# The order in which TensorE takes the chunks of a tile, and its waits for them, in a two-layer graph kernel

**Trace summary.** How to read it: one execution, slowest core, us unless ns; L and a number is a source line. 1 busy time by engine, 2 the same in 40 slices (tenths; PEclk the granted TensorE clock), 3 DMA queues, 4 the chain that set the end, 5 groups by cost and what they waited for, 6 DMA issues and landing times. The chain is left out here.

```text
span 2554.2 us, 39691 instructions
## 1 busy us (share of the span) xinstructions
PE 2273.5 (89%) x8463; PEld 1462.1 (57%) x8464; DVE 1541.1 (60%) x2581; ACT 862.0 (34%) x1476; POOL 1609.7 (63%) x1731
## 2 busy tenths in 40 slices
PE   3999989998989999899996499999999898999975
PEld 2666656665656666688886354454445444444455
DVE  5666656665555566533337576666666665666668
ACT  2343333333333333455546322222222222222236
POOL 6777777777777777100002577777777777777733
PEclk9999999999999999999997699999999999999986
DMA  7778778777877788342327777777777777777788
GB/s 260 237 241 245 243 234 243 230 243 237 242 237 240 241 240 246 108 123 91 96 64 213 248 221 219 218 216 215 215 216 214 221 215 217 214 216 219 213 213 278
DMA packets 167928, 545.45 MB, mean 214 GB/s; under 512 B 31379, under 2 KB 35306, under 8 KB 163122
## 3 DMA queue, kind: packets, MB, share of 16 engines
q0 software_dynamic: 125120, 410.09, 54.9%
q1 hardware_dynamic: 17608, 78.33, 10.1%
q10 hardware_dynamic: 25144, 56.48, 6.3%
HBM read 493.18 MB, written 51.60 MB: 213 GB/s over the span
## 5 line engine op out<-in xcount | busy, mean ns | idle before, releaser
L873 PE MATMUL psum<-ring,select 128*125 x2400 | 1217.8, 607 | 30.4 <-SPq L549 26.4
L592 POOL DMA_INDIRECT ring<-x_in,src_t x782 | 780.1, 998 | 245.6 <-issue 226.0
L592 POOL DMA_INDIRECT ring<-x_d,src_t x782 | 770.5, 985 | 250.1 <-issue 222.1
L912 PE MATMUL psum<-sumsT,w_hi 128*128 128x500 f32 x1248 | 686.2, 566 | 107.9 <-DVE h3T L723 54.1
L692 DVE TENSOR_TENSOR rows_lo<-ring,rows_hi 128x512 fp32r<-128x512 f32 x606 | 403.5, 688 | 467.5 <-ACT rows_hi L986 467.3
L986 ACT ACTIVATE rows_hi<-ring 128x512 fp32r x606 | 369.1, 628 | 932.7 <-SPq L549 859.1
L873 PEld LDWEIGHTS psum<-ring,select 128*125 128x125 f32 x2400 | 406.3, 190 | 243.3 <-issue 192.5
L912 PEld LDWEIGHTS psum<-sumsT,w_hi 128*128 128x128 f32 x1248 | 242.8, 195 | 312.4 <-issue 125.2
L858 PE MATMUL psum<-rows_hi,select_r 128*125 128x512 f32 x600 | 366.3, 611 | 8.4 <-DVE rows_lo L692 8.4
L912 PE MATMUL psum<-sumsT,w_lo 128*128 128x250 f32 x1248 | 353.2, 283 | 0.0
L912 PEld LDWEIGHTS psum<-sumsT,w_lo 128*128 128x128 f32 x1248 | 244.2, 196 | 132.8 <-issue 120.7
(11 more groups left out here) (190 smaller groups left out, 1990.7 us busy)
## 6 DMA issues: line engine op xcount, KB each, us to landing
hidden_d<-of_layer ACTq DMA_DIRECT2D x50, 500.0 KB, 4.3
act_f<-hidden_d SPq DMA_DIRECT2D x24, 1000.0 KB
ring<-x_in,src_t POOLq DMA_INDIRECT x782, 3.9
ring<-x_d,src_t POOLq DMA_INDIRECT x782, 3.7
sums<-x_in ACTq DMA_DIRECT2D x50, 224.0 KB
sums<-x_d ACTq DMA_DIRECT2D x50, 224.0 KB
rows_r<-x_in SPq DMA_DIRECT2D x6, 1120.0 KB
x_d<-rows_r SPq DMA_DIRECT2D x6, 1120.0 KB
```

Source lines behind the costliest of these rows:

```text
L592: nc.gpsimd.indirect_dma_start(slot(c % S), None, table, bass.IndirectOffsetOnAxis(ap=index_of(c), axis=0)).then_inc(gathered[c % S], 16)
L873: whole = nc.tensor.matmul(agg(h), select[h][:, WHOLE_AT.index(p), :], of_chunk(pe, first, place), start=False, stop=n + 1 == WINDOW, skip ...
L912: last = nc.tensor.matmul(out, w[:, k, o * P:(o + 1) * P], moving, start=part == 0, stop=part >= len(parts) - 2, skip_group_check=True)
```

**Timings so far.**

| | before |
|---|---|
| median of 3 runs | 2555.17 us (2554.79 to 2557.73) |
| the profiled execution's own time | 2556.04 us |
| its span | 2554.2 us |
| TensorE busy | 2273.5 us (89%) |
| GpSimd busy | 1609.7 us (63%) |
| VectorE busy | 1541.1 us (60%) |
| ScalarE busy | 862.0 us (34%) |

**Computes.**

```python
agg = jax.ops.segment_sum(x[src], dst, num_segments=N)      # layer 0: N = 6250 rows of 512
h = (1.0 + eps) * x + agg                                   # then @ W1 (512 x 1024), batch norm, relu, @ W2, ...
# layer 1
agg = jax.ops.segment_sum(x[src], dst, num_segments=n)
h = jnp.where(indeg[:, None] > 0, agg, x)                   # then @ W.T (512 x 512) + b, relu, batch norm
```

**Patch.** In both layers a tile's order becomes 1, 0, 3, 2, ..., each split place followed by the whole place beneath it, and then the remaining places in order (16, 17 in layer 0; 8 to 17 in layer 1). A whole place beneath a split one has no wait of its own any more, as TensorE has by then waited for the low part of the later chunk. Of the last places, each still has its wait in layer 0; in layer 1 there is one wait for two places, ahead of the first, for the later of them. The thresholds by which GpSimd knows that a chunk's slot is free go down by one place. In layer 0 three instead of four split rows of a tile are prepared in the iteration before; the fourth is made in the tile's own iteration.

```diff
@@ -64,12 +64,10 @@
 
     def order(self, layer):
 
-        split = self.split_places(layer)
-        whole = [p for p in range(self.WINDOW) if p not in split]
-        order = whole[:1]
-        for k, p in enumerate(whole[1:]):
-            order += [p] + split[k:k + 1]
-        return order
+        order = []
+        for p in self.split_places(layer):
+            order += [p, p - 1]
+        return order + list(range(len(order), self.WINDOW))
 
 
 def sprayed(count):
@@ -240,7 +238,7 @@
         nc.gpsimd.memset(m.ln_eps[:], LN_EPS).then_inc(self.tables, 1)
         nc.gpsimd.iota(self.index[:], [[1, z.CHUNKS]], base=0, channel_multiplier=0, allow_small_or_imprecise_dtypes=True)
 
-        nc.gpsimd.iota(self.need_all[:], [[2 * z.WINDOW, z.ALL_GROUPS], [1, z.STRIDE]], base=z.WINDOW + 2,
+        nc.gpsimd.iota(self.need_all[:], [[2 * z.WINDOW, z.ALL_GROUPS], [1, z.STRIDE]], base=z.WINDOW + 1,
                        channel_multiplier=0, allow_small_or_imprecise_dtypes=True).then_inc(self.tables, 1)
         pool.wait_ge(self.first_known, 1)
         nc.gpsimd.sem_inc(self.waited, 1)
@@ -365,7 +363,7 @@
                                 ).then_inc(self.at_least_done, 1)
         dve.wait_ge(self.need_summed, 1)
         for n, (a, b) in enumerate(((0, self.need_cut), (self.need_cut, z.CHUNKS))):
-            link(nc.vector.scalar_tensor_tensor(self.need[:, a:b], m.bank(4 + n)[0:1, 0:b - a], 2.0 - z.WINDOW,
+            link(nc.vector.scalar_tensor_tensor(self.need[:, a:b], m.bank(4 + n)[0:1, 0:b - a], 1.0 - z.WINDOW,
                                                 self.index[0:1, a:b], ALU.add, ALU.add))
         link(nc.vector.tensor_tensor(self.need_all[:], self.need_all[:], self.need[:], ALU.subtract))
         link(nc.vector.scalar_tensor_tensor(self.need[:], self.need_all[:], flags[:, 1:2], self.need[:], ALU.mult,
@@ -424,7 +422,7 @@
     PIECE_AT = {14 + n * 22 // 15 if layer == 0 else 16 + n: n for n in range(PIECES)}
     assert len(PIECE_AT) == PIECES and max(PIECE_AT) <= 2 * WINDOW
 
-    EARLY = 4 if layer == 0 else 2
+    EARLY = 3 if layer == 0 else 2
     assert EARLY <= SPLIT
     with ExitStack() as ctx:
         sb = lambda name, shape, dt=F32: ctx.enter_context(nc.sbuf_tensor(f"{name}_{layer}", shape, dt))
@@ -761,7 +759,7 @@
                         read_sums(v, tiles(pair, 1), 1)
                         second = first_chunk(dve, tiles(i, 1), g)
                         if layer == 0:
-                            low_rows(v, 0, first, 4, 6)
+                            low_rows(v, 0, first, EARLY, 6)
                             low_part(v)
                             low_rows(v, 0, first, 6, SPLIT)
                             selection(v, 1, tiles(i, 1), second)
@@ -796,7 +794,6 @@
                             low_rows(v + 1, 0, following, 1, 3)
                             add_product(v, pair, 6)
                             statistics(v, pair, 5, 6)
-                            low_rows(v + 1, 0, following, 3, EARLY)
                             add_product(v, pair, 7)
                             statistics(v, pair, 6, KM)
                         else:
@@ -869,7 +866,9 @@
                                     nc.tensor.matmul(count_ps[0:z.NT, bass.ds(tile, 1)], edge_count[:, c, :],
                                                      m.ones[:, 0:1], start=False, stop=c == 1, skip_group_check=True)
                             place = last_place if p + 1 == WINDOW else p
-                            pe.wait_ge(landed, begin + place)
+                            if p > SPLIT_AT[-1] and (n % 2 == 0 or layer == 0):
+                                later = p if layer == 0 else p + 1
+                                pe.wait_ge(landed, begin + (last_place if later + 1 == WINDOW else later))
                             whole = nc.tensor.matmul(agg(h), select[h][:, WHOLE_AT.index(p), :], of_chunk(pe, first, place),
                                                      start=False, stop=n + 1 == WINDOW, skip_group_check=True)
                             if n % 2:
@@ -1065,7 +1064,6 @@
                             high_rows(following_begin, v + 1, 0, following, 2, 3)
                             read_product(v, pair, 4)
                             store(v, pair, 0)
-                            high_rows(following_begin, v + 1, 0, following, 3, EARLY)
                             for o in range(5, KM):
                                 read_product(v, pair, o)
                             store(v, pair, 1)
```

**Effect.** Change in run time: -0.29%.

| | before | after |
|---|---|---|
| median | 2556.56 us (35 runs, 2549.41 to 2561.20) | 2549.26 us (35 runs, 2544.09 to 2553.78) |
| ratio to before | | 0.9971, 95% interval 0.9966 to 0.9977 |
| the profiled execution's own time | 2556.04 us | 2552.02 us |
| its span | 2554.2 us | 2550.2 us |
| its TensorE busy | 2273.5 us | 2263.1 us |

The changed kernel is 0.29% faster, or 7.3 us by the medians: small, but clear of noise. The medians of before over 35 runs and over the first three (2555.17 us) differ by 1.4 us, so the forecast's 2555.3 us was for no change, and the measured time lies 0.7 us under its range. One of the 17 executions of the kernel before that stand beside the first four experiments took 3813.26 us, in a slow state of the chip with a mean granted clock of 0.559, and no ratio uses it.

A forecast was written before the change was run, and what follows sets the result against it. The prediction took GpSimd's issue of gathers to bound both gather stages, with TensorE following. Saved waits, new waits and stage ends summed to 0 us, give or take 2 us: 2555.3 us, range 2550 to 2562 us.

The forecast's parts named there:

- That GpSimd's gathers set the pace of both gather stages, and that they never wait for a free slot: Both gather stages: gathers go out every 1.30 and 1.29 us; gaps ended by a TensorE release are 0.3 us at most.
- That TensorE's saved waits are worth nothing: Steady stretches: fewer waits give TensorE at most 21.2 us, after which it waits for the next chunk instead.
- That the new waits of TensorE fit into its slack: Both layers: an estimated 1 us of new waits in a tile fits into idle 1.2 us (layer 0) and 2 us (layer 1).
- That a reordering on TensorE can't move the pace, so that only what is left at the end of a stage moves the end, 0 us give or take 2 us: Both gather stages: GpSimd issues as before; only the stage ends shift, 1 us or so a layer, either way.
- The strongest way to the other side (TensorE stalled beyond its slack, 2575 us): Layer 0: late fourth split row makes GpSimd wait for slots, 0.8 us in 25 of 50 tiles; slower by over 0.2%: 0.11.

The follow-up runs named there:

- the first four experiments: Layer 0's part alone 2549.50 us, layer 1's alone 2556.05 us (both on the kernel before); subtraction reading PSUM: kernel before 2485.10 us, changed kernel 2487.51 us.

**Why the prediction of no change was wrong.**

**That GpSimd's gathers set the pace of both gather stages, and that they never wait for a free slot: right.** After the change the gaps between gathers are 0.30 us as before, and no release of a slot by TensorE ends a longer one.

**That TensorE's saved waits are worth nothing: right.** With the wait for each whole chunk put back into the changed kernel it took 2547.41 us, 0.9966 of the kernel before (0.9954 to 0.9978), as much of a gain as without them. Layer 1's order and joined waits alone gave 0.9994 (0.9982 to 1.0005).

**That the new waits of TensorE fit into its slack: right.** In layer 0's steady stretch it waits 17.8 us, 22 times, for the fourth low row, and 23.9 us less at the products; no gather is delayed by it.

**That a reordering on TensorE can't move the pace, so that only what is left at the end of a stage moves the end, 0 us give or take 2 us: wrong.** This is the step that failed. The prediction took the mean of 1.30 us from gather to gather as GpSimd's own, and passed over its long ones, which the gathers' line of the kernel before has: minimum 942, median 946, but maximum 1466 ns. A gather of 0.95 us and its gap of 0.30 us make 1.25 us; the rest (the stretch: what the gathers from a layer's 41st on take beyond 946 ns each), 39.5 us in layer 0 and 29.7 us in layer 1, is time in which a gather was held up by VectorE's subtraction of two SBUF operands (ring and high rows). Each long gather had started while a subtraction ran, and ended 0.81 to 0.83 us after that subtraction's end. With the subtraction reading PSUM in place of the ring, in the kernel before, the longest gather of layer 0 from the 21st on took 958 ns and the kernel 2485.10 us, 0.9712 of before (0.9694 to 0.9730). So the pace depends on where in a gather the subtractions fall, and a reordering on TensorE moves them, as ScalarE and VectorE follow its turn of the sums (the transposition of the previous pair's sums).

**The main cause of the gain** is that in layer 0 the subtractions meet fewer gathers: 33.8 us of stretch instead of 39.5 us in this pair of traces, 34.4 against 41.0 us in the mean of three traces with all of layer 0's change and four with none or half of it, for 7.3 us measured. When the collisions are taken away altogether, by subtractions that read PSUM in place of the ring, the change is worth nothing (2487.51 us with it, 2485.10 us without). It takes two parts of the change together: the new order, which puts the fourth split place ahead of the turn of the sums, and the row for that place being made late. Each alone gave nothing (0.9992, interval 0.9982 to 1.0003, and 0.9998, interval 0.9990 to 1.0007). Together they make TensorE wait, once in each pair of tiles (22 times in the steady stretch), for the low row of the fourth split place. A pair has 16 subtractions, eight in a tile; the fourth of them makes this row. The kernel after, from its high row to the seventh and eighth subtraction (timeline, with the gathers between; L855 is the split place, L890 the turn, L975 the high part of the sums):

```profile
518.34 1.67 ACT L985 ACTIVATE rows_hi<-ring 128x512 fp32r x3 [2.25 <-SPq L547]
...
519.71 1.89 DVE L690 TENSOR_TENSOR rows_lo<-ring,rows_hi 128x512 fp32r<-128x512 f32 x3 [1.10 <-ACT rows_hi L985]
...
520.45 0.49 PE L855 MATMUL psum<-rows_hi,select_r 128*125 128x512 f32 x1 [0.79 <-DVE rows_lo L690]
...
520.82 1.00 POOL L590 DMA_INDIRECT ring<-x_in,src_t  x1 [0.30 <-issue]
...
521.03 1.05 PE L890 MATMUL psum<-ident,sums 125*128 125x125 f32 x8
...
522.12 0.95 POOL L590 DMA_INDIRECT ring<-x_in,src_t  x1 [0.30 <-issue]
522.22 0.59 ACT L975 ACTIVATE sumsT<-psum 128x500 fp32r<-128x500 f32 x1 [2.21 <-PE psum L890]
...
523.38 0.95 POOL L590 DMA_INDIRECT ring<-x_in,src_t  x1 [0.30 <-issue]
...
523.86 2.19 ACT L985 ACTIVATE rows_hi<-ring 128x512 fp32r x4 [0.57 <-PE psum L860]
...
524.62 0.95 POOL L590 DMA_INDIRECT ring<-x_in,src_t  x1 [0.30 <-PE psum L872]
524.68 1.29 DVE L690 TENSOR_TENSOR rows_lo<-ring,rows_hi 128x512 fp32r<-128x512 f32 x2 [0.58 <-ACT rows_hi L985]
```

From the low row on this chain runs without slack. The turn starts 0.64 us after the fourth subtraction ends (in 24 of 25 pairs; it was 3.0 to 6.5 us before, where TensorE came to the turn at a time of its own), and the seventh subtraction 3.65 us after the turn, as before. So the seventh starts 3.69 us after the end of the fifth, in 22 of 25 pairs; before, that distance ran from 3.2 to 5.1 us. The fifth in turn meets a gather in 21 of the 25 pairs: here the gather at 520.82 takes 1.00 us and ends 0.82 us after the fifth subtraction, which had ended at 521.00. A held-up gather resets GpSimd's beat to the subtraction that held it up: the next gathers start 0.30, 1.55 and 2.80 us after its end, and the seventh subtraction comes 3.69 - 0.82 = 2.87 us after it, that is 0.07 us behind a gather's start. This is how it comes to stand at the same distance in 22 of 25 pairs, against 5 of 25 before. That place is a clear one for the seventh and eighth subtraction (6.1 us of stretch together before, 0.6 us after) and for the ninth (6.1 and 0.9 us), and a bad one for the tenth (4.8 and 9.7 us). In the mean of the three traces with TensorE's wait and the four without it, these four subtractions cause 10.7 and 16.5 us of stretch, and the twelve others 23.8 and 23.9 us.

**The strongest way to the other side (TensorE stalled beyond its slack, 2575 us): didn't come.** The stall is there, 0.8 us a pair, but the wait for VectorE at the products shrinks by more.

The cause of the gain, fewer collisions in layer 0, and the two parts of the change that it takes are shown by runs. How the wait leads to the fixed place is read from the traces; no run shifted the chain by another small delay to try it. That the fixed place is a clear one for three subtractions and a bad one for only one is luck, as nothing in the change aims at it.

**What to carry to other kernels.**

Where one engine's issue sets the pace, look at the spread of its instructions, not only at the median and the gaps: what the long ones take beyond the median is time that something else can give or take, and here it was 69 of 1925 us in the two stages. Before calling a reordering neutral because it is off the path, ask whether it moves another engine's instructions against those of the engine that sets the pace. A gain of this kind hangs on timing: each of the two parts that make it gave nothing alone. Taking the collisions away was worth ten times as much: 73 us with the subtraction reading PSUM in place of the ring, which gives other sums and so only measures what is there to gain.

**What the runs showed of the hardware.**

- An indirect gather issued by GpSimd takes 942 to 958 ns when VectorE's subtraction reads PSUM in place of one of its two SBUF operands (762 gathers of layer 0, from the 21st on), and up to 1.47 us when it reads both from SBUF.
- In these traces a subtraction holds up a gather only if it began before it and still runs about 0.13 us after its start, and the gather then ends 0.81 to 0.83 us after that subtraction's end (101 gathers of layer 0 and 87 of layer 1 that took over 1.1 us). Subtractions that start while a gather runs cost it nothing (174 gathers of layer 0, 0.95 us at the most).
- Other instructions of VectorE hold up a gather in the same way, and end 0.82 us before it: in the setup, a comparison of two int32 tensors in SBUF (1.09 us) under which a gather took 1.72 us, and a conversion of one int32 tensor to float32 (0.63 us) under which one took 1.30 us in the kernel after.
- The subtraction itself isn't slowed: 686 ns on average with collisions, 681 ns without them.
- VectorE's reduction of 128x1750 elements of one SBUF operand (3.5 us) held up no gather: of 190 gathers of layer 1 that it lay over, wholly or in part, none took over 0.96 us.
